# A third PSUM bank for turned probabilities, two results in other banks, and a new order of work on every engine

## The diff under test

Turned tiles from number 9 on cycle through banks 3, 4 and 7 instead of 3 and 4. The second item's values go to bank 6 instead of 7, and the first item's turned rows (`turn_x1(0)`) to bank 6 instead of 7. The call lists of TensorE, VectorE and ScalarE are put in another order; no call is added or dropped. The second item's `keys`, `key_high` and `key_low` stand earlier in the three lists.

```diff
+def turn_bank(u):
+    return 3 + u % 2 if u < 9 else (3, 4, 7)[u % 3]
...
-        HEAD_BANKS, TURN_BANKS, O_BANK = (0, 1, 2), (3, 4), 5
+        HEAD_BANKS, O_BANK = (0, 1, 2), 5
-        V_BANK, K_BANK = (6, 7), 5
+        V_BANK, K_BANK = 6, 5
...
-                    dst = claim(TURN_BANKS[u % 2], *taken)
+                    dst = claim(turn_bank(u), *taken)
...
-                dst = claim(TAIL_BANKS[b][1], x1T_ok, b + 1) if b == 0 else None
+                dst = claim(TAIL_BANKS[0][0], x1T_ok, 1) if b == 0 else None
...
 # TensorE, up to the second item's keys
             values_of(0, 0)
+            keys(1, 0)
             key_stack(1)
+            query_stack(0)
             values_of(0, 1)
-            query_stack(0)
-            values_of(0, 2)
             key_stack(2)
             scores(0, 3)
-            keys(1, 0)
-            query_stack(1)
-            scores(3, 4)
-            keys(1, 1)
-            scores(4, 5)
-            key_stack(3)
-            scores(5, 6)
-            keys(1, 2)
-            scores(6, 8)
+            values_of(0, 2)
+            scores(3, 4)
+            key_stack(3)
+            scores(4, 6)
+            keys(1, 1)
+            scores(6, 7)
+            keys(1, 2)
+            query_stack(1)
+            keys(1, 3)
+            scores(7, 8)
             turn(0, 1)
-            scores(8, 9)
-            turn(1, 2)
-            scores(9, 10)
-            keys(1, 3)
...
 # TensorE, the end of the heads
-            values(1, 0)
-            scores(59, 61)
-            turn(37, 39)
-            scores(61, 63)
-            turn(39, 41)
-            scores(63, 64)
-            turn(41, 46)
+            scores(63, 64)
+            turn(39, 42)
+            values(1, 0)
+            turn(42, 45)
             turn_x1(0)
-            turn(46, 48)
+            turn(45, 48)
...
 # VectorE, up to the second item's keys
             query_stack(0)
+            maxima(0, 4)
             value_rows(0)
-            maxima(0, 3)
+            maxima(4, 7)
             query_stack(1)
-            maxima(3, 11)
+            maxima(7, 9)
+            key_low(1)
+            maxima(9, 11)
             copy_turned(2, 3)
+            query_stack(2)
             maxima(11, 14)
-            query_stack(2)
-            key_low(1)
...
 # ScalarE, up to the second item's keys
             probabilities(0, 4)
             for t in range(2):
                 key_stack(3, t)
-            probabilities(4, 5)
-            copy_turned(0, 2)
-            probabilities(5, 6)
+            probabilities(4, 7)
             key_high(1)
```

More of the change, by code:

```diff
@@ L294, in values_of @@
                     pe.wait_ge(wv_in, 16)
-                    claim(V_BANK[b], va_ok, 2 * (b + 1))
+                    claim(V_BANK, va_ok, 2 * (b + 1))
                 n = P if c < 2 else LAST
                 for k in range(KT):
-                    mm = nc.tensor.matmul(ps[0:n, V_BANK[b], P * c:P * (c + 1)], cT[b][:, k, P * c:P * c + n], wv[:, k, :],
+                    mm = nc.tensor.matmul(ps[0:n, V_BANK, P * c:P * (c + 1)], cT[b][:, k, P * c:P * c + n], wv[:, k, :],
                                           start=(k == 0), stop=(k == KT - 1))
@@ L515, in _ @@
                 keys(0, t)
-            for t in range(2):
-                queries(t)
+            queries(0)
             key_stack(0)
-            for t in range(2, 4):
+            for t in range(1, 4):
                 queries(t)
             values_of(0, 0)
+            keys(1, 0)
             key_stack(1)
+            query_stack(0)
             values_of(0, 1)
-            query_stack(0)
-            values_of(0, 2)
             key_stack(2)
             scores(0, 3)
-            keys(1, 0)
@@ L529, in _ @@
-            query_stack(1)
-            scores(3, 4)
-            keys(1, 1)
-            scores(4, 5)
-            key_stack(3)
-            scores(5, 6)
-            keys(1, 2)
-            scores(6, 8)
+            values_of(0, 2)
[5 more added lines that the diff above has]
+            keys(1, 2)
+            query_stack(1)
+            keys(1, 3)
+            scores(7, 8)
             turn(0, 1)
-            scores(8, 9)
+            scores(8, 10)
@@ L539, in _ @@
+            query_stack(2)
+            scores(10, 11)
             turn(1, 2)
-            scores(9, 10)
-            keys(1, 3)
-            scores(10, 11)
+            scores(11, 12)
             turn(2, 3)
-            scores(11, 13)
-            query_stack(2)
-            scores(13, 14)
+            scores(12, 14)
+            turn(3, 5)
+            query_stack(3)
+            scores(14, 15)
+            turn(5, 6)
+            scores(15, 16)
+            turn(6, 7)
+            scores(16, 17)
@@ L547, in _ @@
             values_of(1, 0)
-            turn(3, 5)
-            scores(14, 16)
+            turn(7, 8)
+            scores(17, 19)
+            turn(8, 9)
+            scores(19, 20)
             values_of(1, 1)
[L551 to L560, removed]
+            scores(20, 23)
@@ L561, in _ @@
             turn(9, 11)
-            scores(22, 24)
+            scores(23, 24)
             turn(11, 12)
             scores(24, 25)
+            values_of(1, 2)
+            scores(25, 26)
             turn(12, 13)
-            scores(25, 27)
+            scores(26, 27)
             turn(13, 14)
-            scores(27, 28)
+            scores(27, 29)
+            turn(14, 15)
+            scores(29, 30)
             values(0, 0)
-            turn(14, 15)
-            scores(28, 29)
             turn(15, 16)
-            scores(29, 31)
+            scores(30, 32)
@@ L574, in _ @@
             turn(16, 18)
-            scores(31, 34)
+            scores(32, 34)
             turn(18, 19)
             scores(34, 35)
[L578 to L584, removed]
+            turn(19, 21)
+            scores(35, 40)
+            turn(21, 23)
             scores(40, 41)
@@ L587, in _ @@
             scores(41, 43)
+            turn(24, 26)
+            scores(43, 44)
+            turn(26, 27)
+            scores(44, 45)
             values(0, 1)
[L589 to L592, removed]
-            project_out(0, 0)
-            turn(28, 30)
-            scores(47, 49)
+            scores(45, 48)
+            turn(27, 30)
+            scores(48, 50)
+            turn(30, 31)
+            scores(50, 51)
+            turn(31, 33)
+            scores(51, 52)
+            project_out(0, 0)
+            scores(52, 54)
+            turn(33, 34)
+            scores(54, 55)
+            turn(34, 35)
+            scores(55, 56)
+            turn(35, 36)
+            scores(56, 57)
             project_out(0, 1)
-            turn(30, 32)
-            scores(49, 52)
+            scores(57, 60)
+            turn(36, 39)
+            scores(60, 62)
             project_out(0, 2)
-            turn(32, 34)
-            scores(52, 55)
+            scores(62, 63)
             project_out(0, 3)
[L603 to L606, removed]
+            scores(63, 64)
+            turn(39, 42)
             values(1, 0)
-            scores(59, 61)
-            turn(37, 39)
-            scores(61, 63)
-            turn(39, 41)
-            scores(63, 64)
-            turn(41, 46)
+            turn(42, 45)
             turn_x1(0)
-            turn(46, 48)
+            turn(45, 48)
             layer1_q(0, 0)
@@ L629, in _ @@
                 layer1_scores(0, t)
-            for t in range(2):
+            layer1_t(1, 0)
+            layer1_scores(0, 3)
+            for t in range(1, 4):
                 layer1_t(1, t)
-            layer1_scores(0, 3)
-            layer1_t(1, 2)
             layer1_scores(1, 0)
-            layer1_t(1, 3)
-            layer1_scores(1, 1)
             turn_p1(0)
-            for t in range(2, 4):
+            for t in range(1, 4):
                 layer1_scores(1, t)
@@ L691, in value_rows @@
                     V.tensor_tensor(va[b][0:n, c0:c1, :, 0:HD],
-                                    ps[0:n, V_BANK[b], P * c0:P * c1].rearrange("p (c g d) -> p c g d", g=KVH, d=HD),
+                                    ps[0:n, V_BANK, P * c0:P * c1].rearrange("p (c g d) -> p c g d", g=KVH, d=HD),
                                     bv_b[0:n, :].rearrange("p (g d) -> p g d", d=HD).unsqueeze(1).to_broadcast(
@@ L703, in copy_turned @@
                             dve.wait_ge(pv_mm, (g - PR_SLOTS) // QUADS + 1)
-                        V.tensor_copy(pr[:, g % PR_SLOTS, c, :], ps[:, TURN_BANKS[u % 2], 0:JL]).then_inc(pr_dve, 1)
+                        V.tensor_copy(pr[:, g % PR_SLOTS, c, :], ps[:, turn_bank(u), 0:JL]).then_inc(pr_dve, 1)
             def maxima(i0, i1):
@@ L775, in x1_turned @@
                 cs = slice(0, JL if b == 0 else 2 * L)
-                V.tensor_copy(x1T[b][:, cs], ps[:, TAIL_BANKS[b][1], cs]).then_inc(x1T_ok, 1)
+                V.tensor_copy(x1T[b][:, cs], ps[:, TAIL_BANKS[b][b], cs]).then_inc(x1T_ok, 1)
                 if b:
@@ L837, in _ @@
             query_stack(0)
+            maxima(0, 4)
```

(110 more changed lines are left out.)

## The program it belongs to

```python
# layer 0: 32 heads of 16, 8 key/value heads, bias, output projection, residual, layer norm
q = x @ Wq + bq;  k = ctx @ Wk + bk;  v = ctx @ Wv + bv
scores = einsum('bkgld,bksd->bkgls', q, k) * scale + mask
out = softmax(scores) @ v                     # per head
x = layernorm(out @ Wo + bo + x) * gamma + beta
# layer 1: one head of width 512
q = x @ w_q.T;  k = ctx @ w_k.T;  v = ctx @ w_v.T
p = softmax(q @ k.T / sqrt(512))
x = x + alpha * ((p @ v) @ w_o.T)
```

## Baseline

| | before |
|---|---|
| time, median of 2 | 123.16 us |
| the profiled execution: its time, its span | 123.67 us, 121.9 us |
| TensorE matmul busy | 112.2 us (92%) |
| VectorE busy | 66.9 us (55%) |
| ScalarE busy | 58.2 us (48%) |
| chain that ended last | PE 76%, DMA 11%, DVE 4%, ACT 3%, issue 2% |

### Profiler output for the unedited kernel

How to read it: one execution, slowest core, us unless ns; L and a number is a source line. 1 busy time by engine, 2 the same in 40 slices (tenths; PEclk the granted TensorE clock), 3 DMA queues, 4 the chain that set the end, 5 groups by cost and what they waited for, 6 DMA issues and landing times.

```text
span 121.9 us, 2178 instructions; the slowest of 8 cores (117.9 to 121.9 us)
## 1 busy us (share of the span) xinstructions
PE 112.2 (92%) x779; PEld 89.4 (73%) x779; DVE 66.9 (55%) x211; ACT 58.2 (48%) x128; POOL 15.9 (13%) x28
## 2 busy tenths in 40 slices
PE   5999999999989929999999978999989999899990
PEld 1357999789965619937766657497979888799990
DVE  5400555999897728869889996063741052210131
ACT  4001344999999963799999696000001123111000
POOL 7910392030000000160000100000300000000000
PEclk9999999999999985599999999999999999999999
DMA  2999915699921999999950000000000000000004
GB/s 71 228 253 326 280 56 202 111 245 229 223 48 5 193 318 271 361 358 321 362 212 0 0 5 0 0 0 5 0 0 0 0 0 0 0 5 0 0 0 134
DMA packets 5769, 14.70 MB, mean 121 GB/s; under 512 B 1088, under 2 KB 3232, under 8 KB 5120
## 3 DMA queue, kind: packets, MB, share of 16 engines
q1 hardware_dynamic: 5760, 14.57, 41.4%
HBM read 12.99 MB, written 1.58 MB: 120 GB/s over the span
## 4 chain that ended last, share of the span: by engine, by line
PE 76%; DMA 11%; DVE 4%; ACT 3%; issue 2%; SPq 1%; DVEq 0%
PE ps L435 12%; PE ps L353 10%; PE ps L491 9%; PE ps L340 7%; DMA ks<-k_dr 6%; PE ps L267 6%; PE ps L371 5%; DMA k_dr<-k_l 5%; PE ps L477 5%; PE ps L276 4%; PE ps L450 4%; PE ps L286 4%; PE ps L391 3%; PE ps L382 3%; PE ps L298 2%
## 5 line engine op out<-in xcount | busy, mean ns | idle before, releaser
L945 ACT ACTIVATE sc<-sc,nmx 100x361 f32<-100x361 f32 x64 | 34.2, 602 | 0.2
L716 DVE CUSTOM_DVE_ANT_0 sc<-ps,mask_n 100x361 f32<-100x361 f32 x64 | 31.0, 529 | 5.2 <-issue 2.5
L353 PEld LDWEIGHTS ps<-ident,sc 100*128 100x128 f32 x192 | 20.9, 149 | 8.4 <-ACT sc L945 4.5
L353 PE MATMUL ps<-ident,sc 100*128 100x100 f32 x192 | 25.0, 265 | 2.0 <-ACT pr L939 1.1
L340 PE MATMUL ps<-ks,qs 128*100 128x362 f32 x64 | 21.7, 405 | 2.4 <-DMA ks<-k_dr 2.4
L939 ACT ACTIVATE pr<-ps 128x400 f32<-128x400 f32 x36 | 17.2, 504 | 6.3 <-PE ps L353 6.2
L340 PEld LDWEIGHTS ps<-ks,qs 128*100 128x100 f32 x64 | 10.1, 183 | 4.8 <-issue 3.9
L371 PE MATMUL ps<-pr,va 128*32 128x400 f32 (+1 forms) x96 | 8.9, 503 | 0.3 <-ACT pr L939 0.3
L267 PE MATMUL ps<-warm 128*128 128x512 bf16 x21 | 7.6, 536 | 1.4 <-DVE warm L825 1.4
L435 PEld LDWEIGHTS ps<-q_all,w1k 128*128 128x128 f32 x64 | 7.8, 192 | 0.8
L435 PEld LDWEIGHTS ps<-x_all,w1q 128*128 128x128 f32 x64 | 7.5, 192 | 0.9 <-issue 0.7
(11 more groups left out here) (87 smaller groups left out, 134.2 us busy)
## 6 DMA issues: line engine op xcount, KB each, us to landing
cn<-in_ctx SPq DMA_DIRECT2D x2, 768.0 KB, 15.0
cT<-in_ctxT SPq DMA_DIRECT2D x4, 362.0 KB, 7.3
wq<-in_wq SPq DMA_DIRECT2D x4, 256.0 KB, 8.7
wo<-in_wo SPq DMA_DIRECT2D x1, 1024.0 KB, 10.7
w1q<-in_w1q SPq DMA_DIRECT2D x1, 1024.0 KB, 14.2
w1k<-in_w1k SPq DMA_DIRECT2D x1, 1024.0 KB, 15.9
w1v<-in_w1v SPq DMA_DIRECT2D x1, 1024.0 KB, 20.3
w1o<-in_w1o SPq DMA_DIRECT2D x1, 1024.0 KB, 22.5
```

The costliest lines, as they stand in the source:

```text
L353: mm = nc.tensor.matmul(tokens(dst, j), sc[:, (J * g + j) % SC_SLOTS, P * c:P * (c + 1)], ident[0:L, 0:L], is_transpose=True, start=True, ...
L716: V.tensor_tensor_reduce(out=sc[:, i % SC_SLOTS, 0:S], in0=ps[0:L, HEAD_BANKS[i % len(HEAD_BANKS)], 0:S], in1=mask_n[b][0:L, :], scale=1.0 ...
L945: A.activation(t, t, ACT.Exp, bias=nmx[:, i:i + 1], scale=-1.0).then_inc(ex_ok, 1)
```

## On the chip

The edit saved 2.9% of the run time.

The changed kernel takes 119.5 us (median of 11 runs, 118.79 to 120.88) where the kernel before took 123.1 us (median of 10): ratio 0.9713, 95% interval [0.9673, 0.9754], so it is faster by 2.9%.

The account below looks back on a forecast made before the run. TensorE was taken to bound the kernel. A core with undisturbed clock needs 117.9 us; less 0.8, plus 1.8 between span and time, makes 118.9, with a little left over 119.2 us, 80% range 117.6 to 121.6.

Parts of the forecast that it names:

- What the key stop cost before: TensorE on the slowest core: a 2.4 us wait for the second item's keys plus the low clock behind it, together about 4.0 us.
- About 3.2 us earlier ... 2.4 us suffice: Second item's key chain: key_low behind 9 instead of 14 VectorE steps and ahead of two copies, enough to end TensorE's wait.
- strongest way to no gain: Key store waits in the queue behind the context load, keys land at about 45 us as before, time stays near 123 us.
- Recover most, say 0.8 us: TensorE at 69.7 to 74.1 us, idle for 1.1 us: moving the values product of 24 matmuls there saves 0.8 us.
- A third bank alone buys little: Third turn bank at 69.7 to 74.1 us: little gain by itself, as ScalarE is busy 4.17 of 4.40 us.
- The second layer's order at nothing: New order of the calls in the second layer: no gain.
- The key term: Earlier key chain removes TensorE's wait for the second item's keys and the low clock behind it: 4.0 us.
- the late term: Third turn bank and new order fill TensorE's idle time at 69.7 to 74.1 us: 0.8 us.

## Review

### Why the time came out as forecast while the reason for it did not

The forecast was 119.2 us and the time is 119.5. The main cause of the 2.9%, however, is not the one that was forecast: it is the second half of the heads (from tile 32, the first that needs the second item's keys, to layer1_q, the second layer's first product), where the new order together with the third bank for turned tiles takes 29.4 us on every core instead of 32.4 to 33.9.

- **What the key stop cost before was sized about right.** The forecast put TensorE's stop for the keys and the low clock behind it at 4.0 us of the slowest core. From the first head score to tile 32 that core took 24.6 us where an undisturbed one took 22.0, and from there to the second layer 33.7 instead of 32.4: 3.8 us.
- **"About 3.2 us earlier ... 2.4 us suffice" failed, in both parts.** The step counted only VectorE's calls ahead of `key_low`, and it moved the issue of the key store to its landing one for one, less a little. But `key_low` reads k_h, which ScalarE finishes at 26.7 us instead of 27.2 (medians), so VectorE now waits for it (0.4 us on core 7), and the store was issued only 2.1 us earlier. It landed 0.6 us later, and three of eight cores still stop, up to 2.3 us. On core 7 the queue was full until about 34 us. What the forecast named as its strongest way to no gain, a store that waits behind the context load, is what the store did. With the early order alone (the new lists up to tile 33, the old ones behind it) the kernel took 123.82 us against 124.28, 0.7% less. With the loads of the context rows and of x moved behind the keys the changed kernel's store landed 3.2 us earlier (33.7), and no core stopped. The Trainium skill, "DMA: Bandwidth & Descriptors", section "Queues, rings and completion order", says that each DMA engine takes its descriptors in ring order; the traces agree: 36.9 us with those loads ahead of the store, 33.7 with them behind.
- **"Recover most, say 0.8 us" was the term that was mis-sized: the late part saved 3.0 us and more.** The forecast looked for idle time on TensorE and found 1.1 us in its largest place, of which it gave back 0.8. But much of the slack stood as busy time. Here is the second half, before on core 2 and after on core 5 (length, then busy us of TensorE, its weight loads, VectorE, ScalarE and GpSimd, then granted clock, DMA share and GB/s):

```profile
42.12:74.55 32.43, 30.53 (x245) 20.24 (x244) 27.10 (x92) 27.22 (x60) 3.23 (x3) 1.00 0.56 174
42.23:71.66 29.43, 28.61 (x248) 20.03 (x246) 25.54 (x90) 26.60 (x59) 3.10 (x3) 1.00 0.54 179
```

  Of the 3.0 us, 1.1 were idle time of TensorE (1.90 against 0.82 us) and 1.9 its busy time, for the same work. A matmul's busy time here holds waiting in the pipeline. The scores show it, in the kernel before: by the groups of core 2 a score is busy for 381 ns, and in the chain of core 3 three of them pass in 0.49 us where they stand in a row, 0.16 each:

```profile
L340 PE MATMUL ps<-ks,qs 128*100 128x362 f32 x64 | 20.6, 381 | 0.3 <-DVE nmx L716 0.3
```

```profile
60.76 0.49 PE ps L340 x3
```

  That the limit in that half is a loop of TensorE and ScalarE through the turn banks is read from how their waits for each other move with bank and order: TensorE's before the turns and ScalarE's before the copies are 1.3 and 2.2 us in the kernel before, 5.4 and 6.1 with the new order on two banks, 0.8 and 1.5 with the old order on three, 0.2 and 0.4 in the changed kernel.

- **"A third bank alone buys little" held, and missed the point.** The old order with a third bank is 0.8% faster. The new order without it takes 126.31 us, 3.1% slower than before, with 36.0 us in the second half. The bank is worth 6.6 us there to the new order and about 1 to the old.
- **The second layer's order at nothing** held: from layer1_q to TensorE's last matmul it is 40.15 to 40.18 us on all eight cores of either kernel.

So the sum came out by luck. Between the slowest core before and the slowest after, 1.2 us were gained up to tile 32 and 4.3 from there to the second layer, of which about 1.3 was the low clock behind the key stop; 0.8 were lost ahead of the first score and 0.5 at the end. The key term gave about 2.5 us instead of 4.0, the late term 3.0 instead of 0.8.

The two halves are not simply added, since the time is that of the slowest of eight cores and each old half leaves a place where the clock can halve. The old early order leaves a key stop of up to 3.1 us (with the new late order, one core ran 10.5 us at 0.52 behind it). The old late order with two banks leaves the thin stretch before the second layer (four of eight cores fell to half clock there with the early order alone). The changed kernel had no fall of the clock inside TensorE's work on any core of its profile. Why its stop of 2.3 us was not followed by one is open.

### What to carry to other kernels

Where two engines hand tiles to each other through buffers, look at the waits of both in the same stretch before you size a gain by the idle time of the busier one: busy time of short matmuls that wait for their turn looks like work. Try a further buffer and an order that runs further ahead as one change: here the buffer alone made the kernel 0.8% faster, the order alone 3.1% slower, and both 2.9% faster. An earlier step needs all of its inputs earlier: k_l was moved ahead of seven calls, but k_h, which it reads, came only 0.5 us earlier. An earlier store was an earlier landing only with the queue free by then (36.9 against 33.7 us), so read the DMA share between issue and landing, and look at every core when the time is that of the slowest.

### What the runs showed of the hardware

- Half clock (1.2 of 2.4 GHz, granted 0.50) came not only behind a full stop. With two banks and the old late order it came near 70 us on one core of eight before, on four with the early order alone, and on three with two loads moved. On a core of the early order alone TensorE was busy for about two thirds of the stretch before it (1.88 of 3.00 us). With two banks and the new order it came near 50 us on two cores, on one after 1.94 busy of 3.10 us. With three banks in the second half it came there on one profiled core alone, behind the key stop of 3.1 us. The Trainium skill, "TensorE: Matmul & The Clock Gate", section "A second HAM failure mode: psum-queue depth-cycling", tells of a kernel whose cycling through PSUM leaves small gaps by which the clock goes up and down; the traces agree with it on the cores with two banks.
- The length of a stop alone did not decide it: 2.4 us before were followed by 0.58. Stops of 2.3 us after, and of 2.8 us on a core of the old order with three banks, were followed by 1.00.
- A store to DRAM was not reported as landed for 2.0 us in which the DMA engines moved nothing (share 0.00 from 35.6 us to the load's issue at 37.6, core 7 after):

```profile
35.60:37.60 2.00, 2.00 (x22) 1.97 (x20) 2.00 (x10) 2.00 (x6) 0.00 (x0) 1.00 0.00 0
```
